# A cross layer's FFN and its expert routing merged into one block, with folds, first hidden pass and expert weights moved

**Profiler page.** One profiled execution on the slowest core, in us unless ns is written; L12 is line 12 of the kernel. 1 busy time (PEld: TensorE's weight loads), 2 busy tenths in 40 slices (PEclk: granted clock), 3 DMA queues, 4 the chain that ended last, 5 costly groups with the idle time before them and its releaser, 6 DMA issues. The chain is left out here.

```text
span 1359.0 us, 21042 instructions
## 1 busy us (share of the span) xinstructions
PE 1072.8 (79%) x6769; PEld 893.7 (66%) x6770; DVE 936.5 (69%) x1865; ACT 592.4 (44%) x1626; POOL 363.3 (27%) x493
## 2 busy tenths in 40 slices
PE   1599999675787599999425688888888888887887
PEld 1378888552376388889213577776777768776787
DVE  5689999766773012222399998989899898989321
ACT  0244444140361323323002466757665655757553
POOL 1001011100033200000500344626363443636232
PEclk9789999885895699999666799999999999999899
DMA  8015710000006656665270000000000000000000
GB/s 285 16 70 183 248 35 5 1 0 0 1 1 249 254 206 224 240 246 197 66 312 0 1 1 1 8 0 8 0 0 8 0 8 0 8 0 8 1 9 9
DMA packets 23974, 98.88 MB, mean 73 GB/s; under 512 B 3728, under 2 KB 15184, under 8 KB 17584
## 3 DMA queue, kind: packets, MB, share of 16 engines
q1 hardware_dynamic: 16080, 73.60, 14.7%
q10 hardware_dynamic: 5200, 17.37, 3.9%
q0 software_dynamic: 2640, 7.21, 1.5%
HBM read 87.96 MB, written 21.76 MB: 81 GB/s over the span
## 5 line engine op out<-in xcount | busy, mean ns | idle before, releaser
L2008 PE MATMUL bank<-n_hA_hi_reduced,ffn_h 128*128 128x256 f32 x512 | 125.1, 288 | 9.5 <-POOL n_hA_lo_reduced L1831 5.9
L2008 PE MATMUL bank<-n_hB_hi_reduced,ffn_h 128*128 128x256 f32 x512 | 128.7, 294 | 1.5 <-DVE n_hB_lo_reduced L2345 1.5
L2008 PE MATMUL bank<-n_hB_lo_reduced,ffn_h 128*128 128x256 f32 x512 | 124.2, 286 | 0.0
L2008 PE MATMUL bank<-n_hA_lo_reduced,ffn_h 128*128 128x256 f32 x512 | 122.3, 282 | 0.0
L1625 ACT ACTIVATE e_hT<-bank,e_b 128x128 f32<-128x128 f32 x184 | 52.6, 368 | 129.9 <-PE bank L1568 129.9
L2008 PEld LDWEIGHTS bank<-n_hA_hi_reduced,ffn_h 128*128 128x128 f32 x512 | 98.6, 193 | 11.2 <-POOL n_hA_lo_reduced L1831 10.5
L2008 PEld LDWEIGHTS bank<-n_hB_hi_reduced,ffn_h 128*128 128x128 f32 x512 | 100.7, 197 | 3.3 <-issue 3.3
L2259 DVE TENSOR_TENSOR d_prod<-d_qk,d_xT 128x512 f32<-128x512 f32 x128 | 102.1, 837 | 0.5
L2008 PEld LDWEIGHTS bank<-n_hB_lo_reduced,ffn_h 128*128 128x128 f32 x512 | 100.6, 197 | 1.7 <-issue 1.7
L2008 PEld LDWEIGHTS bank<-n_hA_lo_reduced,ffn_h 128*128 128x128 f32 x512 | 98.5, 192 | 0.1
L1650 DVE TENSOR_TENSOR e_y<-bank,e_b 128x256 f32<-128x256 f32 x23 | 9.8, 425 | 125.6 <-PE bank L1580 125.6
(11 more groups left out here) (347 smaller groups left out, 2690.9 us busy)
## 6 DMA issues: line engine op xcount, KB each, us to landing
e_w<-in_W SPq DMA_DIRECT2D x23, 1024.0 KB, 6.1
ffn_weights<-in_F ACTq DMA_DIRECT2D x2, 5632.0 KB, 21.0
e_piece<-ffn_weights SPq DMA_DIRECT2D x11, 1024.0 KB, 4.8
ffn_h<-ffn_weights SPq DMA_DIRECT2D x2, 4096.0 KB, 18.8
ffn_w<-ffn_weights SPq DMA_DIRECT2D x3, 1024.0 KB, 8.3
expert_rows<-zero ACTq DMA_DIRECT2D x1, 2944.0 KB, 10.6
e_xs<-expert_rows SPq DMA_DIRECT2D x23, 128.0 KB, 4.7
expert_out<-e_y POOLq DMA_DIRECT2D x23, 128.0 KB, 2.0
```

The lines of the kernel that those rows point to most:

```text
L2008: last = nc.tensor.matmul(F[f % 2][:, 0:PAIR], weight(w[:, k, f * P:(f + 1) * P], fast), operand(src[part][1][:, k, :], fast), start=(c == ...
```

**Timings so far.**

| what | value |
|---|---|
| median of three runs | 1357.84 us (1355.26 to 1358.79) |
| the profiled execution's time | 1360.66 us |
| its span | 1359.0 us |
| PE busy, DVE busy, ACT busy | 1072.8, 936.5, 592.4 us |
| VectorE starts on the input scale | 325.45 us |
| PE starts on the input's products, and on the hidden maxima | 333.00, 333.44 us |
| last maximum read, hidden scale complete | 354.89, 357.67 us |
| last logits written | 419.85 us |
| first and last operation of the slot chain | 421.17, 429.58 us |
| PE's folds: start of the first; 128 instructions for M take | 424.68 us; 13.92 us |
| DMA share in 421 to 430, 430 to 447, 447 to 467 us | 0.91, 1.00, 0.53 |
| granted TensorE clock in 333 to 358, 358 to 410, 410 to 421, 421 to 447, 447 to 467 us | 0.84, 0.89, 0.66, 0.50, 0.67 |

**Reference program.**

```python
# second sublayer, its end: concatenated = [fused, mean image]
h = jax.nn.relu(bitnet_linear(concatenated, W_f1, b_f1))
x = _layernorm(x + bitnet_linear(h, W_f2, b_f2))
# bitnet_linear: one scale for all of its input, i_scale = max(|x|)/127;
#   round(x / i_scale) @ ternary(W) * (w_scale * i_scale) + b
# third sublayer: top-1 of 8 experts
logits = jnp.einsum('bsd,de->bse', x, router_W) + router_b
probs = jax.nn.softmax(logits, axis=-1)
mask = jax.nn.one_hot(jnp.argmax(probs, axis=-1), N_EXPERTS)
h = jax.nn.relu(jnp.einsum('bsd,edf->besf', x, W1) + b1[:, None, :])
y = jnp.einsum('besf,efd->besd', h, W2) + b2[:, None, :]
x = _layernorm(x + jnp.einsum('bse,besd->bsd', mask * probs, y))
```

**Patch.** One block holds the hidden maxima, the FFN loop and the routing. Two of the four folds into `M` stand at the opening, while VectorE quantises; the other ten stand behind the rank products and go round three pairs of banks instead of two. The maxima may use banks 2 and 3 only once the two folds are copied out. TensorE computes the FFN loop's first hidden block before it turns the hidden maximum. The DMAs of the second expert weights W2 stand at the start of the block, one quarter of them behind the quantised input, whose memory they take. The slot chain is rewritten: `before` holds -1 on and above its diagonal, so that the product yields rank minus total; the sum and the reciprocal of the exponentials, and the experts of the 23 tiles, come after the slots. The first W1 loads wait for the tiles' experts and no longer for the slots, and the first two row loads stand in this block. `ht` moves to other memory.

```diff
-    link(nc.gpsimd.affine_select(out=m.before[:, :], in_=m.onesb[:, :], compare_op=ALU.is_gt, fill=0.0,
+    link(nc.gpsimd.memset(m.before[:, :], 0.0))
+    link(nc.gpsimd.affine_select(out=m.before[:, :], in_=m.before[:, :], compare_op=ALU.is_gt, fill=-1.0,
                                  base=0, pattern=[[1, P]], channel_multiplier=-1))
...
+    h = Space(nc, m.big + 32768, m.big + 49152)
+    ht = [h(f"f_ht{b}", [P, KF, BLK2], F32) for b in range(B)]
...
+    turn = [m.banks[6:8], m.banks[4:6], m.banks[2:4]]
+    G = [m.banks[4:6], m.banks[2:4]] + [turn[n % 3] for n in range(10)]
...
     with nc.Block() as block:
+        @block.sync
+        def _(sp):
+            sp.dma_start(m.w2e[:, 0:4, :, :], ins["W2"][:, 0:4, :, :]).then_inc(m.w2e_loaded, 16)
+            sp.dma_start(m.w2e[:, 6:8, :, :], ins["W2"][:, 6:8, :, :]).then_inc(m.w2e_loaded, 16)
+            sp.wait_ge(qf_ready, 1)
+            sp.dma_start(m.w2e[:, 4:6, :, :], ins["W2"][:, 4:6, :, :]).then_inc(m.w2e_loaded, 16)
...
+            sp.wait_ge(te_ready, 1)
+            for u in range(2):
+                e = sp.value_load(m.te[0:1, u:u + 1], min_val=0, max_val=NE - 1)
+                sp.dma_start(m.e_w1[u][:, :, :], ins["W1"][:, bass.ds(e, 1), :, :].rearrange("p a k n -> (p a) k n")) \
+                    .then_inc(m.w1_loaded[u], 16)
+
+            sp.wait_ge(m.scattered, 16 * NT)
+            for u in range(2):
+                sp.dma_start(m.e_xs[u][:, :], m.xs[u * P:(u + 1) * P, :]).then_inc(m.xs_loaded[u], 16)
+
         @block.tensor
         def _(pe):
...
+            def folded_outputs(n):
+                b, c = (n - 4) // 4, n % 4
+                if n >= 5:
+                    pe.wait_ge(fold_read, n - 2)
...
+            def hidden(j, b, n):
+                for f in range(KF):
+                    if isinstance(n, int) and n == 0:
+                        if f % 2 == 0:
+                            pe.wait_ge(h_read, 4 + (JN - 1) * B * KF + B * KF - 4 + f // 2 + 1)
+                        if f == 6:
+                            largest_turned(1, hmax_ready, hmax_turned)
...
             largest_turned(0, amax_ready, amax_turned)
+            pe.wait_ge(m.raws_loaded, 16 * 2)
+            folded_queries(0)
+            folded_queries(1)
             pe.wait_ge(qf_ready, 1)
...
-            largest_turned(1, hmax_ready, hmax_turned)
...
             turned(n)
             routed(n)
+            pe.wait_ge(hot_ready, 1)
...
+            for n in range(2, 4):
+                folded_queries(n)
+            for n in range(4, 12):
+                folded_outputs(n)
...
+            for n in range(2):
+                folded_queries(n)
+            act.wait_ge(rep_ready, 1)
             hidden(0, 0)
             hidden(1, 1)
...
+            v.sem_inc(h_read, 2)
+            v.wait_ge(avg_done, 1)
...
+            v.wait_ge(fold_read, 2)
+            v.sem_inc(h_read, 2)
...
-            v.wait_ge(exp_done, 1)
-
-            link(V.tensor_reduce(t16[:, 1, :], w[:, :, :], AX.X, ALU.add))
-            link(V.reciprocal(m.gate[:, :], t16[:, 1, :]))
-
             v.wait_ge(iota_ready, 1)
-            link(V.tensor_scalar(hot[:, :, :], d[:, :, :], 0.0, None, ALU.is_equal))
-            link(V.tensor_tensor(w[:, :, :], hot[:, :, :], spread(iota_e[:, :], 1, NT), ALU.mult))
+            link(V.scalar_tensor_tensor(w[:, :, :], d[:, :, :], 0.0, spread(iota_e[:, :], 1, NT), ALU.is_equal,
+                                        ALU.mult))
             link(V.tensor_reduce(t16[:, 2, :], w[:, :, :], AX.X, ALU.max))
-            link(V.tensor_tensor(hot[:, :, :], w[:, :, :], spread(t16[:, 2, :], 2, NE), ALU.is_equal))
-            V.tensor_copy(hotb[:, :], hot[:, :, :].rearrange("p t e -> p (t e)")).then_inc(hot_ready, 1)
+            V.tensor_tensor(hot, w[:, :, :], spread(t16[:, 2, :], 2, NE), ALU.is_equal).then_inc(hot_ready, 1)
...
+            link(V.scalar_tensor_tensor(inc[:, :, :], spread(c8[:, 2, :], 2, NT), float(P), inc[:, :, :], ALU.mult,
+                                        ALU.add))
+
+            link(V.tensor_tensor(w[:, :, :], m.banks[0][:, 0:P].rearrange("p (t e) -> p t e", t=NT),
+                                 inc[:, :, :].rearrange("p e t -> p t e"), ALU.add))
+            link(V.tensor_tensor(w[:, :, :], w[:, :, :], hot, ALU.mult))
+            link(V.tensor_reduce(t16[:, 3, :], w[:, :, :], AX.X, ALU.add))
+            V.tensor_copy(m.slot[:, :], t16[:, 3, :]).then_inc(slot_ready, 1)
 
             link(V.tensor_tensor(te3[:, :, :], spread(c8[:, 1, :], 1, NS), spread(iota_s[:, :], 2, NE), ALU.is_le))
             link(V.tensor_reduce(iota_s[:, :], te3[:, :, :], AX.X, ALU.add))
...
+            V.tensor_scalar(m.te[:, :], iota_s[:, :], float(NE - 1), None, ALU.min).then_inc(te_ready, 1)
+            v.wait_ge(exp_done, 1)
+            link(V.tensor_reduce(t16[:, 1, :], ex[:, :, :], AX.X, ALU.add))
+            link(V.reciprocal(m.gate[:, :], t16[:, 1, :]))
...
-            sp.wait_ge(m.scattered, 16 * NT)
-            for u in range(2):
-                rows(u, u)
```

More of the change, by code:

```diff
@@ L157, in bits_map @@
     m.q = {name: s("q_" + name, [P, k, n], BF16) for name, k, n, _ in BITS if name in ("txt", "f1", "f2")}
+    m.work_q = s.at
     m.wqkv = s("wqkv0", [P, KD, 3 * D], F32)
@@ L160, in bits_map @@
     m.qx = s("qx", [P, KD, N], BF16)
+    m.work_x = s.at
     m.q_txt_sum = s("q_txt_sum", [P, KD, P], BF16)
@@ L1023, in stage_bitffn @@
     pair = lambda name: [sem(f"{name}{b}") for b in range(B)]
[L1024 to L1027, removed]
+    m.w2e_loaded = m.keep("w2e_loaded")
     BLK = 512
     JN = S // BLK
[L1031 to L1058, removed]
-            largest_turned(1, hmax_ready, hmax_turned)
[L1061 to L1109, removed]
@@ L1115, in stage_bitffn @@
     g_done, g_read = sem("f_g_done"), sem("f_g_read")
-    qh_ready = sem("f_qh_ready")
+    qh_ready, rep_ready, x_copied = sem("f_qh_ready"), sem("f_rep_ready"), sem("f_x_copied")
     pair = lambda name: [sem(f"{name}{u}") for u in range(2)]
@@ L1120, in stage_bitffn @@
     s = Space(nc, m.work_a, m.end)
-    h = Space(nc, m.scr_b, m.big + 131072)
+    h = Space(nc, m.big + 32768, m.big + 49152)
     ht = [h(f"f_ht{b}", [P, KF, BLK2], F32) for b in range(B)]
@@ L1127, in stage_bitffn @@
     stats = [s(f"f_stats{u}", [P, 16], F32) for u in range(2)]
+    col = s("f_col", [P, 16], F32)
+    at = s("f_at", [P, KD, B], F32)
+    hm = s("f_hm", [P, B, KF], F32)
     NG = KF // 2
+    iota_ready, diff_ready, exp_done = sem("c_iota_ready"), sem("c_diff_ready"), sem("c_exp_done")
+    hot_ready, rank_done, slot_ready, te_ready = sem("c_hot_ready"), sem("c_rank_done"), sem("c_slot_ready"), sem("c_te_ready")
+    m.scattered = m.keep("scattered")
+    m.w1_loaded, m.bias_loaded = [m.keep(f"e_w1_loaded{u}") for u in range(2)], m.keep("e_bias_loaded")
+    m.xs_loaded = [m.keep(f"e_xs_loaded{u}") for u in range(2)]
+    fold_done, fold_read = sem("x_fold_done"), sem("x_fold_read")
+    w = Space(nc, m.big + 32768, m.big + 49152)
+    m.e_w1 = [w(f"e_w1{u}", [P, KD, FF], F32) for u in range(2)]
+    w = Space(nc, m.work_q, m.work_a)
+    m.e_b2 = w("e_b2", [P, NE, D], F32)
+    w = Space(nc, m.work_x, m.work_a)
+    m.e_b1 = w("e_b1", [P, NE, KF], F32)
+    late_map(nc, m)
+    w = Space(nc, m.late_work, m.end)
+    m.e_xs = [w(f"e_xs{u}", [P, D], F32) for u in range(2)]
+    turn = [m.banks[6:8], m.banks[4:6], m.banks[2:4]]
+    G = [m.banks[4:6], m.banks[2:4]] + [turn[n % 3] for n in range(10)]
+    iota_e = s("c_iota_e", [P, NE], F32)
+    iota_t = s("c_iota_t", [P, NT], F32)
+    iota_s = s("c_iota_s", [P, NS], F32)
+    iota_i = s("c_iota_i", [P, 64], mybir.dt.int32)
+    d = s("c_d", [P, NT, NE], F32)
+    w = s("c_w", [P, NT, NE], F32)
+    ex = s("c_ex", [P, NT, NE], F32)
+    hotb = s("c_hotb", [P, NT * NE], BF16)
+    hot = hotb[:, :].rearrange("p (t e) -> p t e", t=NT)
+    tot = s("c_tot", [P, NE, NT], F32)
+    inc = s("c_inc", [P, NE, NT], F32)
+    big = s("c_big", [P, NE, NT], F32)
+    te3 = s("c_te3", [P, NS, NE], F32)
+    c8 = s("c_c8", [P, 4, NE], F32)
+    t16 = s("c_t16", [P, 4, NT], F32)
     def tile(j, b, u):
@@ L1133, in stage_bitffn @@
     with nc.Block() as block:
+        @block.sync
[4 more added lines that the diff above has]
+            sp.dma_start(m.w2e[:, 4:6, :, :], ins["W2"][:, 4:6, :, :]).then_inc(m.w2e_loaded, 16)
+            sp.dma_start(m.e_b1[:, :, :], ins["b1"]).then_inc(m.bias_loaded, 16)
+            sp.dma_start(m.e_b2[:, :, :].rearrange("p e d -> p (e d)"), ins["b2"].rearrange("e d -> (e d)")
+                         .partition_broadcast(P)).then_inc(m.bias_loaded, 16)
+            sp.wait_ge(te_ready, 1)
[6 more added lines that the diff above has]
+                sp.dma_start(m.e_xs[u][:, :], m.xs[u * P:(u + 1) * P, :]).then_inc(m.xs_loaded[u], 16)
@@ L1134, in _, with folded_queries @@
         @block.tensor
         def _(pe):
+            def folded_queries(n):
+                for h in range(H2):
```

(164 more changed lines are left out.)

123 lines of the change are left out of this document (removed).

**Effect.** The edit saved 0.83% of the run time.

The kernel after takes 1346.45 us (median of five runs, 1342.86 to 1347.18), beside 1355.76 us for the kernel before in the same session (1355.26 to 1358.79). The ratio is 0.9917 (0.9901 to 0.9932): 0.8% faster, 9 to 11 us. The forecast was 1339 us, 19 us faster, in a range of 1332 to 1347 us.

A forecast was written before the change was run, and what follows sets the result against it. One serial path from hidden-layer scale through FFN loop, logits, slots, scatters and barrier to the experts' first rows was taken as the bound; 16.6 us there plus 2 to 3 at the next rows summed to 19, giving 1339 us, range 1332 to 1347.

The forecast's parts named there:

- the first expert rows: End of the routing: TensorE turns the first rows at 449.7 instead of 466.3, a gain of 16.6 us.
- The slot chain: Logits to slots: barrier 1.3 us, exponential's wait and others 1.6, expert list and arithmetic 1.5; slots near 423.8, not 429.75.
- The opening: FFN start: hidden blocks already in the banks save TensorE's first pass and the barrier, about 1.5 us.
- The scatters: After the slots: sixteen issues take 20.3 us, limited by issue; end near 445, land near 447, rows near 449.5.
- the two early folds: FFN start: two folds beside 6.5 us of VectorE preparation, nearly hidden; already done, they take 7 us off the later folds.
- The step that failed: Experts' next rows, which waited 3.5 us behind other loads: those loads start before the first rows arrive, giving 2 to 3 us.
- The base: Whole kernel: the time before the change that the sum went off, 1357.84 us, median of three runs.
- The other side: FFN start: W2's 8 MB hold up folds, maxima wait for banks, FFN clock drops; 1364 us, chance of slower 0.02.

**Why the prediction was right in direction and too large in size.**

The main cause of the measured gain, 9 to 11 us of 1356 to 1358, and its largest single part: 8 MB of expert weights W2 no longer share the DMA engines with the sixteen scatters of the token rows. With W2 alone moved out of the routing, the kernel before went from 1358.4 to 1351.4 us (ratio 0.9941). With W2 put back into the routing of the new kernel, and with it the 1 MB of biases asked for behind it, the ratio to before went from 0.9917 to 0.9947, some 4 us. In the traces it is worth 5.9 us (32.00 against 26.09 from slots to first expert rows, in the old order) and 6.2 us (31.12 against 24.94, in the new one). It is the landing of the scatters, not their issue, that W2 delayed: they are issued one every 1.27 us with it and without it.

The kernel before was traced twice; its first trace is the one that the prediction was made from. Between the second trace and the trace of the kernel after, 12.7 us of span (1357.5 to 1344.8) divide so: FFN opening and loop 3.0 us (95.41 to 92.43 from the input scale's start to the last logits), slot chain 4.3 us (9.89 to 5.55), slots to first expert rows 7.1 us (32.00 to 24.94), start of the stretch 0.3 us; given back 1.1 us in the experts (183.65 to 184.75) and 0.9 us behind them (709.6 to 710.5). Of the 7.1 us, 5.9 are W2; the other 1.2 (26.09 to 24.94) are left for the missing barrier and the folds together.

The forecast gain was 19 us. 16.6 of them were to be there at the first expert rows, where the second trace of before gives 14.7 (464.25 to 449.55); 2 to 3 were to come at the next rows, where 1.1 were lost; and 0.9 more are lost behind the experts, in code that nothing changed.

Point by point:

- **The slot chain** was put at 1.3 + 1.6 + 1.5 us, 4.4 in all. It measured 4.35 us from the last logits to the slots. Right.
- **The opening** was put at 1.5 us for the hidden blocks done ahead. The wait for the first rounding fell from 3.56 to 2.06 us, less 0.5 to 0.8 us by which the opening to the hidden scale grew (32.22 and 32.51 to 33.06); with no folds there it took 32.45 us. Right. The rest of the 3 us is the FFN loop, on which the prediction counted nothing: from first rounding to last logits it takes 57.3 us, where two traces of before show 58.6 and 59.4. It is 57.6 us in the new kernel with all folds late, and 59.4 in the old one with W2 moved, so neither the early folds nor W2 bring it; nothing here takes it apart further.
- **The scatters** were said to end near 445, land near 447, with the rows there at 449.5. They ended at 445.83, had landed at 447.28, and TensorE turned (transposed) the first rows at 449.55. Right for the kernel after. For the kernel before the same step took the wrong thing for the last wait: it named ScalarE's fold copies, which ended at 463.4 with two gaps put down to DMA, and let the two early folds bring 7 us. In a second trace of the unchanged kernel the gaps are absent, the copies end at 454.65, and the rows are still asked for only at 462.19, when the scatters land. With all folds back behind the routing the new kernel takes 1345.84 us, no more. So 16.7 us were met at the first rows against the first trace (466.27) by luck in part: with its gaps the stretch from slots to first rows was 4.5 us longer than in the second (36.52 against 32.00), and an FFN that ended 2.5 us earlier (419.85 against 422.36) took only part of that back.
- **The step that failed** is the next rows' wait: the loads for the next layer were said to start before the first rows are there, for 2 to 3 us more. They start at 449.50, at the same moment as TensorE's work on the first rows: they stand behind the barrier, and SyncE reaches it last, since inside the block it waits for the scatters until 447.28 us. The wait grew from 3.54 to 4.43 us (it was 2.07 us in the second trace of before). With these loads put ahead of the rows it was 0.17 us and the kernel took 1342.93 us. The interval of its ratio overlaps that of the kernel after; in the traces 2.6 us of it lie in this stretch. So a term of about this size was there to be had, and the change did not have it.
- **The base** took 2 us more: the sum went off 1357.84 us, the median of three runs; with two more runs the same kernel had 1355.76 us, in a later session 1358.38 us over 15 runs.
- **The other side**, W2 holding up the opening, did not come: 287 GB/s flow there while the hidden maxima run, and the stretch is as long (33.06 us) as in the new kernel with W2 put back into the routing (33.13).

How the two loads share the engines shows in the packets. With W2 put back into the routing of the new kernel, from 436 to 440 us the queue that holds W2 and the weight loads behind it moved 104 packets and that of the scatters 104, but 1.44 MB against 0.26 MB. The Trainium skill, "DMA: Bandwidth & Descriptors", section "Queues, rings and completion order", says that each DMA engine goes round its queue rows packet by packet; the trace agrees with its equal counts, and with equal counts it is the size of the packets that gives the queue of W2 most of the bytes. The same page, section "Issuing engines are not separate DMA queues", says that transfers started by any engine run on the same 16 DMA engines. The traces agree here too: in 13 us behind the slots the scatters, started by GpSimd, got 0.13 MB through beside W2, started by SyncE, and 1.18 MB without it.

**What to carry to other kernels.**

An issue-bound row of small DMAs is bound by issue only if its landing follows the issue closely; compare the last issue with the moment the waiting queue goes on (1.45 us without a large load beside it, 7.3 to 8.7 us with one). A bulk load that nothing needs soon belongs where the DMA engines are idle, not beside scatters. Where two waits end within a few microseconds of each other, a second trace of the same kernel tells which is there every time, before a change is priced on the other.

**What was not expected of the hardware.**

In one of two traces of the same kernel ScalarE stood still for 5.8 and 6.5 us in its fold copies, although the second time its bank had been complete since 445.28 us and was copied at 453.47; neither trace shows why, and what it was stays open. None of the seven other traces has such a gap, two of them with all of W2 beside the folds. Layer 1 behind the experts, in which no kernel changed anything, took between 707.8 and 710.5 us in eight traces; differences of 3 us there belong to no change. The profiled span of one kernel differed by 1.5 us in two traces, and its stretch from slots to expert rows by 4.5 us.
